# Cross-attention with a scan: another order of TensorE's blocks between scores and logits

## The edit

The lists of calls get another order. Between any two blocks of scores or logits TensorE now has about one block of other products. The exponentials of a pair are called unit by unit, with other ScalarE work between them. Both logits of batch 2 come ahead of batch 3's scores. The three setup products are made during batches 2 and 3 instead of batches 0 to 2. The first rows' projection stands ahead of the logits of (3, 0) instead of behind those of (3, 1), and its residual is added to the bias for the first rows on its own, ahead of the rest. The copies of the turned first rows and of the maxima of (3, 0) go from VectorE to ScalarE; the division of the first rows moves between VectorE's two maxima of (3, 0).

```diff
-        pairs = []
-        for s in range(B):
-            pairs += [("scores", s, 0)]
-            pairs += [("logits", s - 1, 1)] if s else []
-            pairs += [("scores", s, 1), ("logits", s, 0)]
-        pairs += [("logits", B - 1, 1)]
+        pairs = [("scores", 0, 0), ("scores", 0, 1), ("logits", 0, 0), ("scores", 1, 0), ("logits", 0, 1), ("scores", 1, 1),
+                 ("logits", 1, 0), ("scores", 2, 0), ("logits", 1, 1), ("scores", 2, 1), ("logits", 2, 0), ("logits", 2, 1),
+                 ("scores", 3, 0), ("scores", 3, 1), ("logits", 3, 0), ("logits", 3, 1)]
...
-            pool.tensor_tensor(resid[:], resid[:], bo[:].unsqueeze(1).broadcast_to([P, NK, H]), ALU.add)\
-                .then_inc(resid_pre, 1)
+            for first, last in ((0, 1), (1, NK)):
+                pool.tensor_tensor(resid[:, first:last], resid[:, first:last],
+                                   bo[:].unsqueeze(1).broadcast_to([P, last - first, H]), ALU.add).then_inc(resid_pre, 1)
...
+            def keep_maxima(s, g):
+                act.wait_ge(turned_psum, 2 * s + g + 1)
+                act.activation(neg_maxT[s % 2][:, g], bank_of("turned", 2 * s + g)[:, 0], ACT.Identity).then_inc(turned_done, 1)
+
+            def turn_first():
+                act.wait_ge(oT_psum, 1)
+                act.activation(oT_first[:], turn_bank, ACT.Identity).then_inc(oT_done, 1)
...
+            exponentials(0, 0, 0)
             context(2)
             keep_values(1)
-            exponentials(0, 0)
+            exponentials(0, 0, 1)
             states(2)
             keys(2)
-            setup_input()
+            exponentials(0, 1, 0)
+            context(3)
             queries(2)
-            context(3)
-            exponentials(0, 1)
+            exponentials(0, 1, 1)
             keep_values(2)
             states(3)
+            exponentials(1, 0, 0)
             keys(3)
-            exponentials(1, 0)
+            exponentials(1, 0, 1)
             queries(3)
-            exponentials(1, 1)
+            exponentials(1, 1, 0)
+            exponentials(1, 1, 1)
+            keep_values(3)
+            setup_input()
             first_exponentials()
-            keep_values(3)
+            exponentials(2, 0, 0)
+            exponentials(2, 0, 1)
             keep_first()
-            for s in range(2, B):
-                exponentials(s, 0)
-                exponentials(s, 1)
+            exponentials(2, 1, 0)
+            exponentials(2, 1, 1)
+            turn_first()
+            keep_maxima(3, 0)
...
-            setup_rows()
             keep_maxima(1, 1)
             maximum(2, 0, 0)
-            first_maximum()
             maximum(2, 0, 1)
             keep_maxima(2, 0)
-            setup_shift()
             maximum(2, 1, 0)
+            first_maximum()
             maximum(2, 1, 1)
             keep_maxima(2, 1)
+            setup_rows()
             maximum(3, 0, 0)
+            setup_shift()
+            divide_first()
             maximum(3, 0, 1)
-            keep_maxima(3, 0)
             maximum(3, 1, 0)
             maximum(3, 1, 1)
-            divide_first()
             keep_maxima(3, 1)
-            turn_first()
...
             scores(2, 1)
+            first_scores()
+            setup(0)
+            logits(2, 0)
+            maxima(2, 1)
             take_bank("first values", 0)
             pe.wait_ge(exp_done, 8)
             pe.wait_ge(v_done, B)
             values_first(0)
+            first_transposed()
+            logits(2, 1)
+            setup(1)
             scores(3, 0)
+            setup(2)
             pe.wait_ge(exp_done, 12)
             pe.wait_ge(firstT_done, 1)
             values_first(2)
+            scores(3, 1)
+            pe.wait_ge(setup_done, 3)
+            out_transposed()
+            maxima(3, 0)
+            for part in range(4):
+                first_project(part)
             logits(3, 0)
             maxima(3, 1)
+            logits(3, 1)
             two_batches(1, 0, range(0, 4))
```

More of the change, by code:

```diff
@@ L226, in xattn_seq_kernel @@
         singles = [("context", 0), ("x", 0), ("keys", 0), ("queries", 0), ("values", 0), ("context", 1), ("keys", 1), ("x", 1),
[L227 to L233, removed]
+                   ("turned", 0), ("queries", 1), ("context", 2), ("values", 1), ("turned", 1), ("x", 2), ("keys", 2),
+                   ("context", 3), ("queries", 2), ("turned", 2), ("values", 2), ("x", 3), ("keys", 3), ("turned", 3),
+                   ("queries", 3), ("values", 3), ("turned", 4), ("first", 3), ("setup", 0), ("turned", 5),
+                   ("first values", 0), ("firstT", 3), ("turned", 6), ("setup", 1), ("turned", 7), ("setup", 2)]
         def bank_number(what, n):
-            i = singles.index((what, n))
-            return i % 2 if i < in_second else 1
+            if (what, n) == ("setup", 2):
+                return 1
+            return singles.index((what, n)) % 2
         def bank_of(what, n):
@@ L251, in single_read @@
                     "values": (v_done, n + 1), "turned": (turned_done, n + 1), "setup": (setup_done, n + 1),
-                    "first": (first_exp, 1), "firstT": (firstT_done, 1)}[what]
+                    "first": (first_exp, 1), "firstT": (firstT_done, 1),
+                    "first values": (o_done, 1)}[what]
         last_parts = [(slice(0, H // 2), out_bank[(NK - 1) % 2][:, 0:H // 2]), (slice(H // 2, H), turn_bank[:, 0])]
@@ L374, in keep_values, with exponentials @@
                 last.then_inc(v_done, 1)
[L376 to L380, removed]
+            def exponentials(s, g, u):
+                act.wait_ge(logit_psum[u], 2 * (2 * s + g) + 2)
+                act.activation(probs_exp[s][:, NJ * g + 2 * u:NJ * g + 2 * u + 2].rearrange("p j c t -> p (j c) t"),
+                               unit_of("logits", s, g, u)[:], ACT.Exp, scale=SCALE).then_inc(exp_done, 1)
+            def keep_maxima(s, g):
[4 more added lines that the diff above has]
+                act.activation(oT_first[:], turn_bank, ACT.Identity).then_inc(oT_done, 1)
             def setup_input():
@@ L410, in _ @@
             queries(1)
+            exponentials(0, 0, 0)
             context(2)
             keep_values(1)
-            exponentials(0, 0)
+            exponentials(0, 0, 1)
             states(2)
             keys(2)
-            setup_input()
+            exponentials(0, 1, 0)
+            context(3)
             queries(2)
-            context(3)
-            exponentials(0, 1)
+            exponentials(0, 1, 1)
             keep_values(2)
             states(3)
+            exponentials(1, 0, 0)
             keys(3)
-            exponentials(1, 0)
+            exponentials(1, 0, 1)
             queries(3)
-            exponentials(1, 1)
+            exponentials(1, 1, 0)
+            exponentials(1, 1, 1)
+            keep_values(3)
+            setup_input()
             first_exponentials()
-            keep_values(3)
+            exponentials(2, 0, 0)
+            exponentials(2, 0, 1)
             keep_first()
-            for s in range(2, B):
-                exponentials(s, 0)
-                exponentials(s, 1)
+            exponentials(2, 1, 0)
+            exponentials(2, 1, 1)
+            turn_first()
+            keep_maxima(3, 0)
+            for g in range(NG):
+                for u in range(2):
+                    exponentials(3, g, u)
             for t in range(1, T):
@@ L513, in divide_first @@
                                   ALU.mult).then_inc(o_done, 1)
-            def turn_first():
-                dve.wait_ge(oT_psum, 1)
-                dve.tensor_copy(oT_first[:], turn_bank).then_inc(oT_done, 1)
             def divide(k):
@@ L551, in _ @@
             state_statistics(2)
+            maximum(0, 1, 0)
             keep_maxima(0, 0)
-            maximum(0, 1, 0)
             maximum(0, 1, 1)
@@ L562, in _ @@
             maximum(1, 1, 1)
-            setup_rows()
             keep_maxima(1, 1)
             maximum(2, 0, 0)
-            first_maximum()
             maximum(2, 0, 1)
             keep_maxima(2, 0)
-            setup_shift()
             maximum(2, 1, 0)
+            first_maximum()
             maximum(2, 1, 1)
             keep_maxima(2, 1)
+            setup_rows()
             maximum(3, 0, 0)
+            setup_shift()
+            divide_first()
             maximum(3, 0, 1)
-            keep_maxima(3, 0)
             maximum(3, 1, 0)
             maximum(3, 1, 1)
-            divide_first()
             keep_maxima(3, 1)
-            turn_first()
             def make_rows(k):
                 dve.wait_ge(y_psum, B * (k + 1))
-                dve.wait_ge(resid_pre, 1)
+                dve.wait_ge(resid_pre, min(k + 1, 2))
                 dve.tensor_tensor(resid[:, k], y_bank[k], resid[:, k], ALU.add).then_inc(x1_done, 1)
@@ L914, in _ @@
             x_transposed(1)
+            scores(0, 1)
             maxima(0, 0)
             queries(1)
-            scores(0, 1)
+            logits(0, 0)
```

(35 more changed lines are left out.)

## What the kernel has to compute

```python
# per core: 4 batches, 256 positions, H = 256, 8 heads of 32, S = 64, all float32
xn, cn = layernorm(x, g1, beta1), layernorm(ctx, g1, beta1)
x = x + mha(xn, cn, W_qkv, b_qkv, W_o, b_o)        # softmax(q k / sqrt(32)) v
u = (layernorm(x, g2, beta2) @ W_in.T + b_in) @ Bmat
for t in range(256):                                # one step after the other
    s = silu(s @ A.T) + u[t]; states[t] = s
out = x + states @ Cmat + (probs.mean(1) @ W_prog.T + b_prog)
```

## Where the time went without the edit

| | before |
|---|---|
| device time, median of 3 | 224.48 us (224.12 to 224.98) |
| profiled execution, its device time | 224.77 us |
| its span, slowest core (core 4) | 222.6 us, mean granted clock 0.958 |
| core 3 | 218.8 us, mean granted clock 0.980 |
| other cores | 216.0 to 221.1 us |
| PE busy in the span | 202.2 us (91%) |
| ACT busy / DVE busy | 79.3 us (36%) / 68.1 us (31%) |
| PE waiting for maxima (L472), in logits | 2.7 us in 3 waits |
| PE waiting for exponentials (L379), in scores | 1.4 us in 2 waits |

### One profiled run, no edit

How to read it: one execution, slowest core, us unless ns; L and a number is a source line. 1 busy time by engine, 2 the same in 40 slices (tenths; PEclk the granted TensorE clock), 3 DMA queues, 4 the chain that set the end, 5 groups by cost and what they waited for, 6 DMA issues and landing times.

```text
span 222.6 us, 8208 instructions; the slowest of 8 cores (216.0 to 222.6 us)
## 1 busy us (share of the span) xinstructions
PE 202.2 (91%) x3746; PEld 126.7 (57%) x3746; DVE 68.1 (31%) x181; ACT 79.3 (36%) x317; POOL 36.2 (16%) x44
## 2 busy tenths in 40 slices
PE   7499887889985897899999999999999999999992
PEld 7377566667664675465655654655555555443221
DVE  0655471424545253132222311321312312210000
ACT  2022464464443335233333333333333333333330
POOL 2249828004300002001020020010100200200000
PEclk9859999999998579999999999999999999999998
DMA  4899200000000000000000000000100000000000
GB/s 112 239 318 216 67 1 0 3 1 0 3 3 0 3 0 3 3 3 3 16 16 3 26 3 3 28 3 3 29 3 4 26 3 6 24 3 13 15 0 24
DMA packets 5682, 6.85 MB, mean 31 GB/s; under 512 B 464, under 2 KB 5136, under 8 KB 5648
## 3 DMA queue, kind: packets, MB, share of 16 engines
q1 hardware_dynamic: 5232, 5.81, 9.7%
q10 hardware_dynamic: 416, 0.52, 0.9%
HBM read 5.28 MB, written 1.05 MB: 28 GB/s over the span
## 4 chain that ended last, share of the span: by engine, by line
PE 83%; ACT 5%; DVE 4%; DMA 3%; issue 2%; POOL 0%; DVEq 0%; ACTq 0%
PE unit L850 31%; PE unit L1068 11%; PE bank L799 5%; PE unit L724 5%; PE unit L705 4%; PE bank L673 4%; PE bank L863 4%; PE unit L887 4%; PE bank L683 3%; ACT probs_exp L379 3%; DMA c_in<-in_ctx 3%; PE unit L898 2%; PE bank L843 2%; DVE neg_max L472 2%; PE bank L691 2%
## 5 line engine op out<-in xcount | busy, mean ns | idle before, releaser
L850 PE MATMUL unit<-packed 128*32 128x192 f32 (+3 forms) x510 | 111.5, 313 | 0.0
L436 ACT ACTIVATE yu<-unit 64x4 f32<-64x4 f32 x255 | 43.6, 171 | 86.8 <-PE unit L1068 86.8
L1068 PEld LDWEIGHTS unit<-yu,packed 128*32 128x32 f32 x1020 | 36.8, 108 | 58.7 <-ACT yu L436 50.1
L1068 PE MATMUL unit<-yu,packed 128*32 128x4 f32 x1020 | 59.1, 183 | 0.6 <-DVE yu L603 0.6
L850 PEld LDWEIGHTS unit<-packed 128*32 128x32 f32 x510 | 42.6, 110 | 0.0
L799 PE MATMUL bank<-v_aug,probs_exp 128*32 128x33 f32 x896 | 31.6, 202 | 0.0
L472 DVE TENSOR_REDUCE neg_max<-unit 128x4 f32<-128x1024 f32 x16 | 18.9, 1221 | 20.6 <-PE unit L705 20.6
L324 POOL TENSOR_TENSOR rstd<-rstd,minus_half 128x1 f32<-128x1 f32 x8 | 4.4, 555 | 121.7 <-DVE rstd L593 121.7
L379 ACT ACTIVATE probs_exp<-unit 128x1024 f32<-128x1024 f32 x16 | 15.5, 1021 | 19.2 <-PE unit L728 19.2
L799 PEld LDWEIGHTS bank<-v_aug,probs_exp 128*32 128x32 f32 x896 | 19.7, 110 | 0.3 <-issue 0.2
L724 PE MATMUL unit<-qT,kT 32*128 32x256 f32 x128 | 12.0, 462 | 2.7 <-DVE neg_max L472 2.7
(11 more groups left out here) (114 smaller groups left out, 203.5 us busy)
## 6 DMA issues: line engine op xcount, KB each, us to landing
c_in<-in_ctx SPq DMA_DIRECT2D x4, 256.0 KB, 9.5
resid<-in_x SPq DMA_DIRECT2D x4, 256.0 KB, 9.6
out<-out_sb SPq DMA_DIRECT2D x8, 128.0 KB
x_in<-in_x SPq DMA_DIRECT2D x3, 256.0 KB, 10.0
packed<-in_pack SPq DMA_DIRECT2D x1, 736.0 KB, 11.9
wkv<-in_wkvT SPq DMA_DIRECT2D x1, 512.0 KB, 9.3
x_in<-in_x ACTq DMA_DIRECT2D x1, 256.0 KB, 6.3
wq<-in_wqT ACTq DMA_DIRECT2D x1, 256.0 KB, 7.8
```

What stands on the lines that cost most here:

```text
L436: act.activation(yu[0:S, t // TO, :, t % TO], z_bank, ACT.Silu).then_inc(y_ready, 1)
L850: pe.matmul(clock_bank[:, 0:columns], aT2[:, 0:HD], woT[:, 0, 0:columns], start=True, stop=True, tile_position=(0, P - HD))
L1068: z = pe.matmul(z_bank[HD * i:HD * i + HD], aT2[:, HD * i:HD * i + HD], yu[:, (t - 1) // TO, :, (t - 1) % TO], start=True, stop=True, tile ...
```

## On the chip

The edit saved 6.6% of the run time.

| | before | after |
|---|---|---|
| device time, median | 224.65 us (4 runs, 224.12 to 224.98) | 210.19 us (4 runs, 209.3 to 219.3) |
| ratio to before | | 0.934, 95% interval 0.929 to 0.940 |
| profiled execution, its device time | 224.77 us | 209.79 us |
| its span, slowest core | 222.6 us (core 4, clock 0.958) | 207.7 us (core 6, clock 0.987) |
| its other cores | 216.0 to 221.1 us | 204.0 to 206.9 us |

In one of the four runs after (219.3 us), and in some of the experiments' runs, cores of one die show mean clocks of about 0.85; the ratios leave such runs out.

A forecast was written before the change was run, and what follows sets the result against it. TensorE, waiting in turn on VectorE's maxima and ScalarE's exponentials, was taken to set the order before 255 unchanged dependent scan steps. Of 4.2 us gained up to the first scan step, 3.3 were counted: 221.2 us, range 218.0 to 225.3.

The forecast's parts named there:

- earlier stretches give back little ... some 0.5 us: Stretches before the last part: exponentials taken unit by unit free accumulators sooner, but their work is unchanged; some 0.5 us gained.
- about 2 us: Setup products, as a cost: about 2 us of work moves from the middle to behind the scores of (2,1).
- The tail: From the scores of (2,1) to the first scan step: 22.5 us added up block by block, against 26.2 in the trace.
- up to 2.9 us: End of the stage: with the projection ahead of batch 3's logits, row statistics start right behind the maxima's copy; up to 2.9 us gained.
- The cost feared for the division between two maxima: VectorE waits for the first values' products before the second maximum of (3,0); about 1 us lost.
- The clock: Slowest core, 70 to 80 us: lower clock costs 2 to 3 us; spreading other products removes idle time and perhaps the drop.
- That a drop would return on some core: A clock drop may return elsewhere on one of eight cores, so 3.3 of the 4.2 us were counted.
- the slower outcome that was feared: Bare waits around the last pairs and the division in the maxima's way start a longer low clock: 226.5 us; slower 0.16.

## Looking back

### Why the prediction was wrong

The direction was right and the size was not: 221.2 us was forecast, 218.0 to 225.3 as the range, and 210.19 us came.

**The main cause.** TensorE no longer stands idle between the first and the sixth block of scores. In that stretch it had waited 6.4 us of 43.6, nearly all of it in seven waits for ScalarE's copies and exponentials and VectorE's maxima, and now waits 0.2 us. This is the largest part of the gain, 6.4 of the 15.0 us by which the first scan step comes sooner on the slowest core. With the new order in this stretch alone, and everything behind it and the setup products as before, the stretch took 37.2 us instead of 43.6 at full clock, and the kernel 214.68 us instead of about 224.8; what it gained beyond these 6.4 us fits the lower clock, which only two of its eight cores then showed in the last part, against six before. With the old order put back in this stretch alone the kernel took 218.04 us, against 210.19. It takes two lists at once: with TensorE's order new but ScalarE's exponentials at their old places the kernel took 216.83 us, with the exponentials early but TensorE's order old 216.81 us. The first waits for exponentials (5.0 us in three waits), the second for maxima (2.3 us in two) and copies.

**The step that failed: "earlier stretches give back little ... some 0.5 us".** On the slowest cores the stretch from the first scores to the scores of (2,1) gave 12.0 us: 5.3 by work that moved out of it (the next step), 0.6 by shorter busy time, and 6.15 by idle time that went. For the order alone, with the same work in the stretch, it was 6.4 us where 0.5 had been counted. The prediction reasoned that exponentials unit by unit leave ScalarE's work unchanged, and so little could change. But TensorE set the time there, and its idle time was to be read, not ScalarE's work: the windows of before show 43.61 us with 37.22 busy. It had looked at two kinds of waits alone, 2.7 us for maxima and 1.4 for exponentials in the whole kernel, and not at TensorE's five waits for ScalarE's copies and the first rows' exponentials (2.2, 0.9, 0.6, 0.6 and 0.5 us), which make up 4.8 of the 6.3 us in this stretch. The new interleaving of blocks took all of them away. The Trainium skill, *TensorE: Matmul & The Clock Gate*, "Step-by-step: what each phase is for", says that matmuls stay in program order and only weight loads are pulled ahead. The trace of before agrees: the keys' products of batch 2 stood 2.24 us waiting for one copy, and no product of a later block ran in that time (timeline of TensorE, core 4: start, us, what):

```profile
32.22 0.38 PE L715 MATMUL bank<-ident,neg_max 128*128 128x128 f32 x2
34.85 1.97 PE L673 MATMUL bank<-cnT,wkv 128*128 128x256 f32 x8 [2.24 <-ACT xnT L350]
```

So where a block stands in TensorE's list decides which waits it meets.

**A term left out of the sum.** The prediction added setup to the last part as "about 2 us" and never took it off the stretch that it left. The setup products alone kept TensorE busy 4.1 us in the earlier stretch when they were put back there (35.45 us against 31.3), twice what was counted, and with the first rows' scores it was 5.3 us (36.65 us). Moving the setup products gained 2.4 us: with them alone put back, both stretches together took 58.4 us instead of 56.0. That is because the last part had waits to put it in: at full clock 22.8 us with 17.1 busy before, 24.45 us with 22.0 busy after.

**The tail.** 22.5 us were forecast from the scores of (2,1) to the first scan step; it took 24.45 us. The moved work was about 5 us where 2 had been counted, and the stretch ran over by 1.95. How that divides further stays open, as the forecast gives its block by block count only as a total. The term for the first rows' projection, "up to 2.9 us", came to 2.3: from the start of the copy of the last turned maxima to the first scan step it was 8.0 us before (81.78 to 89.80) and 5.75 after (69.05 to 74.80). The row statistics did begin right behind the copy, with the residual's addition at 69.39 us, 3.0 us sooner after it than before. But 0.7 us was lost again behind them: TensorE reached the turning of the normalised rows 0.8 us after they were ready (71.83 to 72.64 us), with the products of `keep_clock_before` ahead of it (0.83 us in the chain), which are only there to keep its clock up. Before, these fell into a wait of TensorE. The copy of after, in the timeline of VectorE (start, us, what):

```profile
69.05 0.42 DVE L494 CAST neg_maxT<-bank 128x256 fp32r<-128x256 f32 x1 [0.84 <-PE bank L724]
```

The cost feared for the division between two maxima was real on VectorE, where the second maximum of (3,0) began 1.0 us after the first had ended (63.70 to 64.73 us). On TensorE, which sets the time, it came out at half: 0.5 us of waiting.

**The clock.** Right in kind and near in size. 2 to 3 us were expected; the last part of the slowest core of before took 3.4 us longer (26.23 us) than that of a core at full clock (22.80). In the profiled execution after, all eight cores show 1.00 from 18.78 us to the first scan step. That the spreading in the last part does this is borne out: no core lost its clock there in the profiled execution of any of the six kernels with the new order of that part, while with its old order six of eight lost it behind the old order of the earlier stretch and two of eight behind the new one. The same page of the Trainium skill, "What's actually happening", describes two states of the clock gate, half and full rate; the 0.50 and the 1.00 of the traces agree. That a drop would return on some core was the reason to take less than the sum, and the slower outcome that was feared, 226.5 us, rested on it; in the profiled execution none returned. It did return with the old order put back in the earlier stretch: there the clock fell in 30 to 40 us on six of eight cores.

**The sum.** At full clock 66.4 - 56.0 = 10.4 us are the order (6.4 the earlier stretch, 1.6 the last one, 2.4 the place of setup), 3.4 us are the lower clock of the slowest core, and 1.2 us come from its scores starting earlier: 15.0 us, as the first scan step shows. Where the 10.4 us are split among the three depends a little on the order in which they are changed. The 1.2 us at the start are not from the order of these blocks but from which core is slowest: that start differs among the cores of one execution by more (see the last section).

### What to carry to other kernels

Where an engine works through a fixed list and sets the time, read busy against length for each stretch of it, and add up *all* its waits, the short ones for copies as well: their sum is about what another order can give there (here 6.3 us of waits, and 6.4 us gained). Work that moves from one stretch to another is to be subtracted where it leaves, and then priced by the idle time where it arrives.

With buffers handed round in a ring, the order of the engine that fills them and that of the engine that frees them go together: the second alone gave 1.0 us here, the first alone 1.6, both 6.8. On the side that frees them the work is to be called as soon as its input is there (called later, behind one or two copies, it cost 3.4 us), and the second release is not to stand ahead of a copy that is needed sooner (1.8 us).

### What the runs showed of the hardware

With one and the same order, TensorE's clock fell on some cores and not on others. Before, the clock from 63.57 to 75.20 us was 0.70, 1.00, 0.85, 1.00, 0.81, 0.73, 0.85 and 0.74 on cores 0 to 7, with TensorE busy 8.5 to 8.8 of these 11.6 us on all of them. That the cores were up to 4.6 us apart in the program there (the scores of (2,1) start at 59.2 to 63.8 us) may play a part; what tips the clock stays open.

The start is what now tells the cores apart. After, the clock to 18.78 us was 1.00 on cores 0, 3, 4 and 7, with spans of 204.0 to 204.6 us, and 0.91 on cores 1, 2, 5 and 6, with spans of 206.6 to 207.7 us. On core 3 the scores of (0,0) start at 15.16 us, on core 6 at 18.78. The first block of keys starts at 9.15 us and takes 1.97 us on core 3; it starts at 11.48 and takes 3.41 us on core 6. So 2.3 of the 3.6 us are there before the keys, and no clock made them: VectorE's first statistics of the context, which wait for its DMA, start at 4.16 us on core 3 and at 6.49 on core 6. Another 1.4 us are the keys at the lower clock. The device time is that of the slowest core, so the uneven start holds up to 3.7 us of span (207.7 - 204.0). Whether it can be kept was not tried.
